# A decoder block: skip, bias and residual as matmuls, three evictions on ScalarE, two norms merged

### What is the reference?

```python
x = x + mixer(layernorm(x))
x = x + attention(layernorm(x), context)
x = x + experts(layernorm(x))

def mixer(x):
    h = layernorm(x) * g + b
    x_h, res = split(h @ W_in.T)
    x_h = silu(conv4(x_h) + conv_b)
    dt, Bm, Cm = split(x_h @ W_x.T)
    dt = softplus(dt @ W_dt.T + b_dt)
    y = selective_scan(x_h, dt, Bm, Cm, A) + x_h * D_param   # 256 channels, 16 states
    return x + alpha * ((y * silu(res)) @ W_out.T)
```

### What was edited?

- The skip `x_h * D_param` is no longer added by VectorE; TensorE adds it into `Y` with a diagonal matrix, at slots 4 and 12 (`direct`). VectorE multiplies `Y` by `silu(res)` directly (`gate`); before, GpSimd did that from the buffer `yd`.
- The bias of the time steps is a matmul of one row. The absolute value, exponential and logarithm are taken once over both halves; VectorE makes the step in one instruction (`steps`), where there were two on VectorE and two on GpSimd.
- The residual is a matmul with the identity into `T[0]`; `alpha` is folded into the weights. ScalarE evicts the mixer's result, the queries and the attention's output. The output bias of the attention is added there too, and taken off again ahead of the attention's norm.
- The second norm's scale is worked out from the first one's variance v, as (v(1+eps) + eps^2)^-0.5, so its own centring, square and variance are gone.
- The constant of masked scores is -1e30, and the query's factor for fully masked rows is gone.

```diff
 def center_x(r):
     pe.wait_ge(Aa.sem, Aa.at("xT", r))
...
+    mm(M[0], center[:, :], xT[:, :]).then_inc(Ap.sem, 1)
...
+def direct(r, b):
+    for d in range(DT):
+        mm(Y[:, d, :], diagD[:, d, :], xh[:, r % 2, d, b * SEQ:(b + 1) * SEQ], start=False, stop=False, skip_group_check=True)
...
 def steps_in(r):
     pe.wait_ge(Aa.sem, Aa.at("xd", r))
+    for d in range(DT):
+        mm(M[d], wdtT[:, d, :], dtr[:, :], stop=False)
+        m = mm(M[d], bdtr[0:1, d * P:(d + 1) * P], onec[0:1, 0:1].to_broadcast([1, TOK]), start=False)
...
 def sum_states(r, k):
-        pe.wait_ge(s_yd, r * 4 + 2 * b)
+        pe.wait_ge(s_gy, r * NB + b)
...
 def mixer_out(r):                      # TensorE, slot 4
-    pe.wait_ge(s_gy, 4 * (r + 1))
+    pe.wait_ge(s_xres, r + 1)
+    mm(T[0][:, :], ident[:, :], xres[:, r % 2, :], stop=False)
+    pe.wait_ge(s_gy, NB * (r + 1))
...
+def inverse_roots_x(r):                # ScalarE, slot 14
+    act.wait_ge(Ap.sem, Ap.at("var", r))
+    A(rstd[:, :], M[1], ACT.Ln, bias=epsc[:, 0:1]).then_inc(Aa.sem, 1)
+    act.wait_ge(Aa.sem, Aa.at("ln", r))
+    A(rstd[:, :], rstd[:, :], ACT.Exp, scale=-0.5).then_inc(Aa.sem, 1)
+    A(sq[:, :], M[1], ACT.Ln, bias=epsc[:, 1:2], scale=1.0 + EPS).then_inc(Aa.sem, 1)
+    act.wait_ge(Aa.sem, Aa.at("ln2", r))
+    A(sq[:, :], sq[:, :], ACT.Exp, scale=-0.5).then_inc(Aa.sem, 1)
...
+def queries(r):                        # ScalarE, slot 9
+    act.wait_ge(Tp.sem, Tp.at("q", r))
+    A(qT[:, :, :].rearrange("p b s -> p (b s)"), T[1][:, :], ACT.Identity, bias=bq[:, 0:1], scale=float(HD) ** -0.5).then_inc(Ta.sem, 1)
+def mixer_out(r):                      # ScalarE, slot 5
+    act.wait_ge(s_wo, r + 1)
...
+    A(x1T[:, r % 2, :], T[0][:, :], ACT.Identity, bias=bo[:, 0:1]).then_inc(s_x1, 1)
+def att_out(r):                        # ScalarE, slot 5
+    act.wait_ge(Tp.sem, Tp.at("wo", r))
...
+    A(x2, T[1][:, :].rearrange("p (t c) -> p t c", c=D), ACT.Copy).then_inc(Ta.sem, 1)
...
+def steps(r):                          # VectorE, slot 11
+    v.wait_ge(Aa.sem, Aa.at("L", r))
+    v.scalar_tensor_tensor(dtm[:, r % 2, :, :], Mb[:, :, :], 0.0, soft[:, :, :], ALU.max, ALU.add).then_inc(Av.sem, 1)
...
-def skip(r, b):                        # VectorE, slots 9 and 2
+def gate(r, b):
     v.wait_ge(s_ns, r * STEPS + 8 * (b + 1))
-    for d in range(DT):
-        v.scalar_tensor_tensor(yd[:, d, :], xh[:, r % 2, d, b * SEQ:(b + 1) * SEQ], dpar[:, d:d + 1], Y[:, d, :],
-                               ALU.mult, ALU.add).then_inc(s_yd, 1)
...
+    v.tensor_tensor(gy[:, :, half], Y[:, :, :], sres[:, r % 2, :, half], ALU.mult).then_inc(s_gy, 1)
...
-def gate(r, b):                        # GpSimd, slots 10 and 3
-    for d in range(DT):
-        pool.wait_ge(s_yd, r * 4 + 2 * b + d + 1)
...
-        TT(gy[:, d, b * SEQ:(b + 1) * SEQ], yd[:, d, :], sres[:, r % 2, d, b * SEQ:(b + 1) * SEQ], ALU.mult).then_inc(s_gy, 1)
```

More of the change, by code:

```diff
@@ L46 @@
 EXP_LN = "natural_log_exp_and_others"
-MASKED = -1e9
+MASKED = -1e30
 class Part:
@@ L136, in decoder @@
         alph = sb("alph", [P, 1])
+        bdtr = sb("bdtr", [1, DI])
+        diagD = sb("diagD", [P, DT, P])
+        ncbo = sb("ncbo", [P, 1])
         bq = sb("bq", [P, 1])
@@ L140, in decoder @@
         bv = sb("bv", [P, 1])
-        epsc = sb("epsc", [P, 1])
+        epsc = sb("epsc", [P, 2])
         idle = sb("idle", [P, 2])
@@ L268, in decoder @@
         Y = ps("Y", [P, DT, SEQ])
-        M = [ps("M0", [P, 512]), ps("M1", [P, 512])]
+        Mb = ps("Mb", [P, DT, 512])
+        M = [Mb[:, d, :] for d in range(DT)]
         T = [ps("T0", [P, 512]), ps("T1", [P, 512])]
-        Up = [(Rp[:, 0, :, :], Rp[:, 1, :, :]), tuple(m[:, :].rearrange("p (j t) -> p j t", j=2) for m in M)]
+        Up = [(Rp[:, 0, :, :], Rp[:, 1, :, :]), tuple(m.rearrange("p (j t) -> p j t", j=2) for m in M)]
         Down = Rp[:, 2, :, 0:D]
@@ L292, in decoder @@
         s_c = sem("s_c")
[L293 to L296, removed]
+        Ap = Marks(sem("Ap"), "tr cen var cv0 cv1 rs0 rs1 wx dt")
+        Aa = Marks(sem("Aa"), "xT sq ln rs ln2 rs2 h0 xh0 xh1 sr0 sr1 xd az ea L")
+        Av = Marks(sem("Av"), "xn h0a dt")
+        s_xres = sem("s_xres")
         s_bcs = sem("s_bcs")
@@ L305, in decoder @@
         s_ns = sem("s_ns")
-        s_yd = sem("s_yd")
         s_gy = sem("s_gy")
@@ L310, in decoder @@
         Tp = Marks(sem("Tp"), "kv cen var q " + " ".join(f"s{i}a s{i}b" for i in range(NB * QT)) + " m st00 st01 st10 st11 o wo")
-        Ta = Marks(sem("Ta"), "KT V sq ln rs m e00 e01 e10 e11 ld rd")
-        Tv = Marks(sem("Tv"), "xq q " + " ".join(f"mx{i}a mx{i}b" for i in range(NB * QT)) + " m0 ma mb mc md me n x2")
+        Ta = Marks(sem("Ta"), "KT V sq ln rs q m e00 e01 e10 e11 ld rd x2")
+        Tv = Marks(sem("Tv"), "xq " + " ".join(f"mx{i}a mx{i}b" for i in range(NB * QT)) + " m0 ma mb mc md me n")
         s_kb = sem("s_kb")
@@ L317, in decoder @@
         s_bg = sem("s_bg")
+        s_dg = sem("s_dg")
         Fp = Marks(sem("Fp"), "g pf")
@@ L390, in decoder @@
         NTURN = len(turns)
+        SCALED = DT * TAPS // 4 + 2 + DT
         MIXER = DT * TAPS // 4 + 2 + DT
-        NPRE = 1 + DT * TAPS + 12
+        NPRE = 1 + DT * TAPS + 8
         block = es.enter_context(nc.Block())
@@ L598, in turn_x, with center_x, variance_x @@
                 m.then_inc(Ap.sem, 1)
[L600 to L612, removed]
+            def center_x(r):
+                pe.wait_ge(Aa.sem, Aa.at("xT", r))
+                if r >= 4:
+                    pe.wait_ge(Fv.sem, Fv.at("pos", r - 4))
+                mm(M[0], center[:, :], xT[:, :]).then_inc(Ap.sem, 1)
+            def variance_x(r):
+                pe.wait_ge(Aa.sem, Aa.at("sq", r))
+                mm(M[1], mean[:, :], sq[:, :]).then_inc(Ap.sem, 1)
             def conv(r, d):
@@ L658, in turn_contexts @@
                     pe.wait_ge(s_c, 16)
-                    pe.wait_ge(s_pre, NPRE + 2)
+                    pe.wait_ge(s_pre, NPRE + 1)
                 else:
-                    pe.wait_ge(s_k, 4)
+                    pe.wait_ge(s_k, 3)
                 for t in range(4):
@@ L752, in scores_e @@
                 if r == 0:
-                    pe.wait_ge(s_k, 4)
+                    pe.wait_ge(s_k, 3)
                 if r + 3 < ROUNDS:
-                    pe.wait_ge(Aa.sem, Aa.at("ln2", r + 3))
+                    pe.wait_ge(Aa.sem, Aa.at("rs2", r + 3))
                 if part_of(r):
@@ L787, in slot @@
                 prev, tail = behind(r)
+                if r < ROUNDS and k in (4, 12):
+                    direct(r, k // 8)
                 if tail:
@@ L831, in slot @@
                     if k == 13:
[L832 removed]
+                        center_x(r + 2)
                     if k == 14:
[L834 to L836 removed]
+                        variance_x(r + 2)
                 if prev and k >= 14:
@@ L841, in _ @@
             turn_x(0)
-            for n in (1, 2):
-                center_x(0, n)
-                variance_x(0, n)
+            center_x(0)
+            variance_x(0)
             pe.wait_ge(s_w, WALL)
@@ L862, in _ @@
             x_proj(0)
-            steps_in(0, 0)
-            steps_in(0, 1)
+            steps_in(0)
             pe.wait_ge(s_pre, NPRE)
             turn_x(1)
-            center_x(1, 1)
+            center_x(1)
             turn_weights(MIXER, NTURN)
-            variance_x(1, 1)
-            for t in range(QT):
-                mm(T[0][:, t * P:(t + 1) * P], kanyb[:, t, :], ident[:, :])
+            variance_x(1)
             mm(T[0][:, SEQ + 8:SEQ + 8 + EXPERTS], center[:, :], wgs[:, :])
             mm(T[0][:, SEQ:SEQ + 1], attT[:, 3, :], bv[:, :]).then_inc(s_tr, 1)
-            center_x(1, 2)
-            pe.wait_ge(s_pre, NPRE + 2)
+            pe.wait_ge(s_pre, NPRE + 1)
             def sums(r, k):
@@ L941, in tile_down @@
                 m.then_inc(s_dn, 1)
-            pe.wait_ge(s_yd, 4 * ROUNDS)
+            pe.wait_ge(s_gy, NB * ROUNDS)
             tile_in(0)
@@ L963, in _, with square_x @@
             act.preload_act_table_set(EXP_LN)
[L964 to L973, removed]
+            def square_x(r):
+                act.wait_ge(Ap.sem, Ap.at("cen", r))
+                A(sq[:, :], M[0], ACT.Square).then_inc(Aa.sem, 1)
@@ new lines, in att_square, with att_inverse_root @@
+            def att_square(r):
+                act.wait_ge(Tp.sem, Tp.at("cen", r))
+                A(sqt[:, :], T[0][:, :], ACT.Square, bias=ncbo[:, 0:1]).then_inc(Ta.sem, 1)
+            def att_inverse_root(r):
+                act.wait_ge(Tp.sem, Tp.at("var", r))
+                A(rstdt[:, :], T[1][:, :], ACT.Ln, bias=epsc[:, 0:1]).then_inc(Ta.sem, 1)
+                act.wait_ge(Ta.sem, Ta.at("ln", r))
+                A(rstdt[:, :], rstdt[:, :], ACT.Exp, scale=-0.5).then_inc(Ta.sem, 1)
@@ new lines, in queries @@
+            def queries(r):
[3 more added lines that the diff above has]
+                act.wait_ge(s_wo, r + 1)
+                if r >= 2:
```

(128 more changed lines are left out.)

101 lines of the change are left out of this document (33 added, 68 removed).

### Where does the old version spend its time?

How to read it: one execution, slowest core, us unless ns; L and a number is a source line. 1 busy time by engine, 2 the same in 40 slices (tenths; PEclk the granted TensorE clock), 3 DMA queues, 4 the chain that set the end, 5 groups by cost and what they waited for, 6 DMA issues and landing times. The chain is left out here.

```text
span 984.4 us, 13090 instructions
## 1 busy us (share of the span) xinstructions
PE 761.7 (77%) x3911; PEld 489.6 (50%) x3911; DVE 725.1 (74%) x1142; ACT 526.4 (53%) x1272; POOL 680.7 (69%) x527
## 2 busy tenths in 40 slices
PE   4677558679668868967986897686769798899892
PEld 1234334345335425524643553463447588798782
DVE  3179997978897798979879888969944536455682
ACT  3556568558747856774794676457125233233220
POOL 1139999779679879978978997898732435645442
PEclk9968579989889988988998897878799999999997
DMA  2343373363237326423732642386037336787882
GB/s 58 96 163 129 106 264 136 105 192 115 73 108 234 132 67 188 136 88 112 234 131 74 180 138 88 100 258 181 9 103 200 99 109 186 199 242 219 255 266 86
DMA packets 114086, 144.21 MB, mean 146 GB/s; under 512 B 18328, under 2 KB 87589, under 8 KB 114016
## 3 DMA queue, kind: packets, MB, share of 16 engines
q1 hardware_dynamic: 109024, 134.84, 45.1%
q0 software_dynamic: 4992, 8.54, 2.5%
HBM read 110.62 MB, written 34.55 MB: 147 GB/s over the span
## 5 line engine op out<-in xcount | busy, mean ns | idle before, releaser
L1242 POOL TENSOR_TENSOR prod<-hst,BC 128x1024 f32<-128x1024 f32 x128 | 302.6, 2364 | 86.5 <-DVE hst L1418 86.2
L1418 DVE TENSOR_TENSOR_SCAN hst<-dA,Rp 128x1024 f32<-128x1024 f32 x128 | 292.7, 2287 | 11.9 <-issue 0.4
L1020 ACT ACTIVATE dA<-dtm,Aneg 128x255 f32<-128x255 f32 x512 | 216.5, 495 | 83.7 <-DVE hst L1418 83.5
L589 PE MATMUL Y<-prod,ident 128*128 128x256 f32 x512 | 155.3, 435 | 48.2 <-POOL prod L1247 40.3
L1350 POOL DMA_INDIRECT y2d<-prod,back x92 | 91.4, 994 | 123.8 <-DVE prod L1710 102.3
L1247 POOL TENSOR_TENSOR prod<-prod 128x512 f32<-128x512 f32 x128 | 163.8, 1280 | 10.0
L1409 DVE TENSOR_TENSOR Rp<-BC,Rp 128x1024 f32<-128x1024 f32 x128 | 156.4, 1222 | 4.2 <-DMA BC<-bcd 2.1
L589 PEld LDWEIGHTS Y<-prod,ident 128*128 128x128 f32 x512 | 102.7, 214 | 106.3 <-POOL prod L1247 63.0
L589 PEld LDWEIGHTS Rp<-BC,prod 128*128 128x128 f32 x736 | 90.0, 193 | 4.9 <-issue 2.6
L589 PE MATMUL Rp<-BC,prod 128*128 128x128 f32 x736 | 90.7, 277 | 0.6 <-DVE prod L1710 0.6
L589 PE MATMUL T<-Kbd,qT 64*128 64x512 f32 x128 | 60.8, 848 | 39.0 <-DVE mx L1447 36.3
(11 more groups left out here) (231 smaller groups left out, 1229.0 us busy)
## 6 DMA issues: line engine op xcount, KB each, us to landing
BC<-bcd SPq DMA_DIRECT2D x64, 1024.0 KB, 5.6
BC<-in_L_ffn_W SPq DMA_DIRECT2D x92, 256.0 KB, 3.4
xsd<-blank SPq DMA_DIRECT2D x18, 1056.0 KB, 11.8
BC<-xsd SPq DMA_DIRECT2D x46, 132.0 KB, 2.4
soft<-in_L_ffn_b SPq DMA_DIRECT2D x46, 64.0 KB, 4.1
xin<-in_x SPq DMA_DIRECT2D x8, 256.0 KB, 5.1
x2d<-x2o SPq DMA_DIRECT2D x8, 256.0 KB, 2.5
E<-x2d SPq DMA_DIRECT2D x4, 512.0 KB, 5.9
```

Source lines behind the costliest of these rows:

```text
L589: return pe.matmul(o, l, r_, start=start, stop=stop, **kw)
L1020: m = A(dA[:, k % RING, i, 1:SEQ], dtm[:, r % 2, d, b * SEQ + 1:(b + 1) * SEQ], ACT.Exp, scale=Aneg[:, d, c * NC + i:c * NC + i + 1])
L1242: TT(prod[:, k % RING, :, :], hst[:, k % RING, :, :], BC[:, (k // 2) % BCR, 1, :, :], ALU.mult).then_inc(s_pd, 1)
L1418: v.tensor_tensor_scan(hst[:, k % RING].rearrange("p n s -> p (n s)"), dA[:, k % RING].rearrange("p n s -> p (n s)"), U.rearrange("p n s - ...
```

### What were the times without the change?

| | |
|---|---|
| median of 3 runs | 986.35 us (980.56 to 990.33) |
| the profiled execution | 986.2 us, span 984.4 us |
| busy: TensorE / VectorE / GpSimd / ScalarE | 761.7 / 725.1 / 680.7 / 526.4 us |
| same, share of the span | 77 / 74 / 69 / 53% |
| mean granted TensorE clock | 0.894 of full speed |

### Faster or slower?

Slower: a run takes 4.6% more time than it did.

The change made the kernel slower: 1033.1 us (1022.05 to 1042.35, median of 10 runs) against 986.22 us (980.56 to 993.41) before, a ratio of 1.0456 with a 95% interval of 1.0407 to 1.0506. Two of the ten runs after, 1040.53 and 1042.35 us, were slow ones with a granted TensorE clock of 0.851; ratios here are taken from fast runs alone, by which the change lost 45.0 us where the medians give 46.9.

A forecast was written before the change was run, and what follows sets the result against it. VectorE was taken to set the loop's pace; 2.8 us of work and 5.7 of waits gave 8.5 a round, 64 us in seven and a half rounds, plus some 3 before, a third expected back: 940 us, 918 to 964.

The forecast's parts named there:

- take on 1 to 2 us, off the path: In each round, TensorE and ScalarE were each to gain 1 to 2 us of work that delays nothing.
- the gate waits for the last sum: In the loop, VectorE's gate would still wait for the last sum, one reason a third of the gain comes back.
- are taken after the logarithm and a slot later: Step sizes on VectorE: most of their 7.1 us wait goes, 1.5 us a round, because they are made later.
- VectorE sets the pace: In the loop of eight rounds VectorE was taken as the limit, busy 69.51 of 80 us against GpSimd's 68.58.
- 2.8 was forecast: Work leaving VectorE per round, 2.8 us: skip 0.4, evictions of mixer, queries and output 2.2, clamps 0.2.
- the second norm's wait: VectorE's 13.3 us in four rounds, 3.3 a round, would vanish, the norm's scale being ready a slot earlier.
- the mixer's wait: VectorE's wait for the mixer in each round: its removal was to add about 0.9 us to the saving.
- The reverse that was named, ScalarE: In slots 5 to 9 ScalarE's in-order waits starve the scan, 10 us a round, about 1000 us; chance of slower 0.03.
- some 3 us ahead of the loop: Before the eight rounds begin, a saving of some 3 us was added to the 64 us from the rounds.
- The expert stage, forecast as untouched: The final stage of some 250 us, at the end of the kernel, was to stay as it was.

### Why was the prediction wrong?

Forecast were 940 us, 918 to 964, and a faster kernel; it became 46.9 us slower (1033.1 us against 986.2; 45.0 by the ratio of 1.0456). A round's sixteen slots each hold one scan on VectorE; the interval of a slot is the time from its scan to the next one, as a mean of rounds 2 to 6.

**The main cause is the bias of the time steps as a matmul of its own.** With the bias taken into the step-size matmul as one more row, and nothing else altered, the kernel took 1000.05 us in place of 1033.1, so the bias matmuls cost 33.1 of the 46.9 us (31.8 of 45.0 by the ratios). The prediction had TensorE "take on 1 to 2 us, off the path". That step failed in place and size: TensorE's busy time grew by 34.6 us in all (761.7 to 796.3), 4.3 for each of the eight rounds, and on the path. In slot 9 the path runs through TensorE: VectorE makes the normalised queries in slot 8, TensorE then has the query matmul, the step sizes, and the sum of the last states, and VectorE's gate in slot 9 waits for that sum. The prediction did say that the gate waits for the last sum, but not that the change put work ahead of it. In the round shown the stretch for the step sizes went from 1.91 to 6.01 us, since the passes doubled in number and the granted clock fell from 1.00 to 0.50 within it; VectorE's wait there was 27.8 us in four rounds, where it had been 5.6. With the bias as a row the stretch took 1.82 us, and the interval of slot 9 fell from 11.4 to 5.6. Why the clock falls in this stretch in some rounds and not in others stays open. TensorE's share of busy time, 64.63 us of 80 in one stretch of the rounds before, could not show this; the order of TensorE's own program could have.

The Trainium skill says on its page "TensorE: Matmul & The Clock Gate", under "Why this matters for your kernels", that a single matmul with 32 rows of contraction takes the same time as one with 128. The traces agree, and for one row too: the shortest pass of one row took 589 ns and the shortest of 128 rows 594 (512 columns, upper level of the clock), and 97 rows took 592 where 64 took 589.

**A wait was moved from VectorE to TensorE and counted as gone.** The step sizes "are taken after the logarithm and a slot later", so VectorE no longer waits there: true. But the bank they are read from is then freed a slot later, and TensorE's count matmuls of slot 11 waited 5.8 us for it each round, with the scores behind them. Made in slot 10, the step sizes left a wait of 1.0 us, and the kernel took 1021.7 us. Without the bias matmuls the same move gave 9.3 us (1000.05 to 990.79). The two causes together are 42.3 of the 46.9 us (40.4 of 45.0 by the ratios).

**"VectorE sets the pace" was read from a share of busy time and was wrong for the first half of the round.** Much of what was forecast to leave VectorE did leave: its busy time fell by 20.5 us (725.1 to 704.6), 2.6 a round where 2.8 was forecast, the interval of slot 1 fell by 3.7 us with the second norm's wait gone (3.3 forecast), and that of slot 5 by 2.2 without the mixer's wait and the evictions. Then VectorE arrived early at results that came no sooner: 2.2 us were lost in slot 3 (the attention's sums) and 4.9 in slot 8 (its norm, waited for up to 6.0 us, against 1.7 before). The Trainium skill's page "Perfetto Trace Analysis" advises under "Identifying the Most-Contended Engine" to improve the engine of the highest occupancy first. In the stretch that was read that was VectorE with 69.51 of 80 us, and the change that took work off it lost time by what it put on TensorE and ScalarE; no run relieved VectorE alone, so the advice itself is not tested here.

What may have held the first half can be read from GpSimd's timeline. Here the kernel before:

```profile
368.67 1.04 POOL L1293 DMA_INDIRECT xsd<-x2o,slots  x1 [0.15 <-issue]
...
386.12 2.38 POOL L1242 TENSOR_TENSOR prod<-hst,BC 128x1024 f32<-128x1024 f32 x1
```

and the change without the bias matmuls and with the earlier step sizes:

```profile
363.03 1.04 POOL L1306 DMA_INDIRECT xsd<-x2o,slots  x1
...
380.50 2.38 POOL L1262 TENSOR_TENSOR prod<-hst,BC 128x1024 f32<-128x1024 f32 x1
```

From the first scatter to the product behind the last one it is 17.45 us in the first (368.67 to 386.12) and 17.47 in the second: eight scatters and the state products follow each other with gaps of 0.3 us at most in both. TensorE waits in order for the products folded here before it takes the attention's scores (2.34 us at 376.85 in the second), so the attention would come no earlier. On TensorE's chain after that, from the weighted values to the mixer's output, the skip and residual matmuls added 0.86 us each in the second kernel, from the start of each to that of the next instruction. That GpSimd's stretch and these two matmuls account for the rest of the missing gain is argued from the traces; no run took either away.

**The reverse that was named, ScalarE, was right in the engine and wrong in the way.** The scan was never starved: it waited 0.5 us for the decays in the whole span. But the evictions of the mixer's result and of the attention's output, waited for in order in slot 5 (2.0 and 4.1 us at a time), put ScalarE's later work off, and the attention's norm with it. With these two back on VectorE, on top of the bias as a row and the earlier step sizes, the kernel took 973.43 us in place of 990.79: 17.4 us (16.9 by the ratios). That kernel is 1.25% faster than before (ratio 0.9875, 0.9834 to 0.9915), and that is all that the rest of the change (the merged norm, the gate on VectorE, the queries on ScalarE, the skip and residual matmuls) was worth together there.

Two smaller terms: some 3 us ahead of the loop came out as 1.2 (first scan at 49.48 in place of 50.69 us). The expert stage, forecast as untouched, took 6.8 us longer from the last scan to the end (275.0 to 281.8). In all six variants of the change that were run it took 3.6 to 9.9 us longer than before as well, so it doesn't hang on the bias matmuls, the slot of the step sizes or the two evictions; what it comes from is not known.

### What carries over to other kernels?

Work added on an engine with room on average can cost its full length when a result that others wait for stands behind it in the same queue: here eight passes in the place of four took 6.0 us and more in the place of 1.9, the clock's fall to half included. So read the order of that queue at the slot in question. Where the contraction has a spare row, a bias goes there and not into a matmul of its own: the passes took 592 ns with 97 rows and 589 with 64, and the kernel was 33.1 us faster. When a read of a bank is put later, look for the next writer of that bank on every engine: the wait saved on the reader reappears there.

### What did the runs show of the hardware?

In the round shown of the kernel after, the granted clock fell to 0.50 while TensorE was at work without a gap (from 439.8 us on; the fall came at about 442). In the kernel with bias matmuls of 128 rows the same eight passes took 4.13 us in one round and about 7.8 in others.

VectorE's small product of step sizes and inputs (256 elements) took 959 ns in the mean after and 732 before, from 260 to 580 us. The mean hides two cases. It took 0.41 to 0.43 us where it began ahead of GpSimd's next product or when one was just ending, and up to 1.85 us where one of GpSimd's products was under way; then it ended 0.29 us behind that product:

```profile
425.93 1.53 DVE L1406 TENSOR_TENSOR Rp<-dtm,xh 128x256 f32<-128x256 f32 x1
```

```profile
424.82 2.35 POOL L1265 TENSOR_TENSOR prod<-hst,BC 128x1024 f32<-128x1024 f32 x1
```

The first ends at 427.46 us, the second at 427.17. With the two evictions back on VectorE, which moves this product in time, it took 0.41 to 0.45 us in every round.
